# Cross attention: who adds the mask to which pair of heads, and one exponential a chunk

**Profile.** How to read it: one execution, slowest core, us unless ns; L and a number is a source line. 1 busy time by engine, 2 the same in 40 slices (tenths; PEclk the granted TensorE clock), 3 DMA queues, 4 the chain that set the end, 5 groups by cost and what they waited for, 6 DMA issues and landing times. The chain is left out here.

```text
span 2213.5 us, 28969 instructions
## 1 busy us (share of the span) xinstructions
PE 1742.1 (79%) x9640; PEld 837.7 (38%) x9640; DVE 1454.6 (66%) x3924; ACT 1140.5 (52%) x1434; POOL 826.1 (37%) x542
## 2 busy tenths in 40 slices
PE   5989747878878878888876755999999995299990
PEld 4556522222322232223222332433333324188880
DVE  6232449999999999999984744888898825111112
ACT  1221123878777878787886313666666670022220
POOL 3066042666566656666665521101001001500005
PEclk9999968999999999999998768999999996599995
DMA  5966164223322332232200296000000002155544
GB/s 157 119 224 220 42 212 118 76 76 99 97 72 73 104 92 71 74 106 81 74 25 8 84 136 80 21 18 18 9 18 9 1 2 84 56 182 189 189 142 119
DMA packets 136902, 197.98 MB, mean 89 GB/s; under 512 B 13921, under 2 KB 107497, under 8 KB 136766
## 3 DMA queue, kind: packets, MB, share of 16 engines
q1 hardware_dynamic: 132414, 185.20, 30.7%
q0 software_dynamic: 4352, 11.09, 1.6%
HBM read 157.73 MB, written 39.69 MB: 89 GB/s over the span
## 5 line engine op out<-in xcount | busy, mean ns | idle before, releaser
L590 PE MATMUL pT<-k_mem,qm_mem 115*128 115x400 bf16 (+5 forms) x1106 | 369.6, 350 | 121.7 <-DVE xnT L748 65.9
L615 PE MATMUL pS<-qm_mem,k_mem 115*128 115x512 bf16 (+2 forms) x1472 | 425.1, 368 | 3.2 <-ACT probsT_mem L693 1.1
L703 ACT ACTIVATE probsT_mem<-probsT_mem 128x1024 f32<-128x1024 f32 (+1 forms) x416 | 415.0, 1050 | 0.0
L748 DVE CUSTOM_DVE_ANT_0 pT<-pT,k_mem 128x400 f32<-128x400 f32 (+1 forms) x682 | 390.2, 599 | 28.5 <-PE pT L590 28.1
L630 PE MATMUL pV<-probsT_mem,v_aug 128*17 128x512 f32 (+4 forms) x2944 | 368.9, 573 | 13.6 <-ACT probsT_mem L703 12.2
L886 POOL TENSOR_TENSOR probsT_mem<-probsT_mem,x_mem 128x1024 f32<-128x1024 f32 x128 | 303.1, 2368 | 164.0 <-ACT probsT_mem L691 160.6
L693 ACT ACTIVATE probsT_mem<-pS 128x1024 f32<-128x1024 f32 (+3 forms) x320 | 273.1, 896 | 170.8 <-PE pS L618 88.3
L691 ACT ACTIVATE probsT_mem<-pS 128x1024 f32<-128x1024 f32 (+1 forms) x208 | 213.0, 1024 | 142.0 <-PE pS L615 139.6
L590 PEld LDWEIGHTS pT<-k_mem,qm_mem 115*128 115x128 bf16 x1106 | 100.8, 97 | 430.0 <-DVE xnT L748 209.3
L886 POOL TENSOR_TENSOR probsT_mem<-probsT_mem,xnT 128x1024 f32<-128x1024 f32 (+1 forms) x80 | 189.3, 2367 | 110.6 <-ACT probsT_mem L691 106.1
L590 PE MATMUL pM<-k_mem,qm_mem 115*128 115x400 bf16 (+5 forms) x558 | 195.8, 351 | 41.3 <-DVE xnT L748 34.0
(11 more groups left out here) (222 smaller groups left out, 2362.1 us busy)
## 6 DMA issues: line engine op xcount, KB each, us to landing
k_mem<-in_L_ffn_fc_w SPq DMA_DIRECT2D x32, 1024.0 KB, 8.2
k_mem<-mask SPq DMA_DIRECT2D x64, 400.5 KB, 3.2
k_mem<-mask SPq DMA_DIRECT2D x64, 400.0 KB, 3.2
k_mem<-in_mask_1x1xSxS_fk SPq DMA_DIRECT2D x16, 800.5 KB, 4.5
mask<-k_mem SPq DMA_DIRECT2D x16, 800.5 KB, 4.2
xnT<-mask SPq DMA_DIRECT2D x48, 256.0 KB, 3.0
qm_mem<-cq_parts SPq DMA_DIRECT2D x112, 64.0 KB, 2.9
k_mem<-fk_parts SPq DMA_DIRECT2D x28, 256.0 KB, 16.8
```

The source lines that it names most:

```text
L590: pe.matmul(y_bank(k)[:, 0:w], st.q[0:CROWS, n % 3, r, tq * P:(tq + 1) * P], st.keys[0:CROWS, GH * g + r, start:start + w], start=True, st ...
L615: mm = pe.matmul(pS[0:rows, r, 0:QB - off], st.keys[0:CROWS, GH * g + r, kt * P:kt * P + rows], st.q[0:CROWS, n % 3, r, off:QB], start=Tru ...
L703: act.activation(out, out, ACT.Exp, scale=-1.0).then_inc(st.probs, 1)
L748: dve.tensor_tensor_reduce(scores, scores, mask, 1.0, FAR, ALU.add, ALU.min, out)\
```

**Old kernel.**

- time, median of 3 runs: 2217.58 us (2214.72 to 2221.38)
- the profiled execution: 2215.19 us, span 2213.5 us
- busy over the span: TensorE, VectorE, ScalarE, GpSimd: 1742.1, 1454.6, 1140.5, 826.1 us
- cross attention: about 333 to 1210 us of the span
- in 333 to 1210 us, busy: TensorE, VectorE, ScalarE, GpSimd: 704.32, 800.42, 676.86, 534.02 us
- granted TensorE clock there: 0.98 of full speed

**Reference program.**

```python
def _L0_xattn_ref(v, k, q, mask, Wq, bq, Wk, bk, Wv, bv, Wo, bo):
    NEG_INF_SCALE = -1000000000.0                 # 16 heads, DEPTH 16
    qh = _split_heads(q @ Wq + bq)
    kh = _split_heads(k @ Wk + bk)
    vh = _split_heads(v @ Wv + bv)
    logits = jnp.einsum('bhqd,bhkd->bhqk', qh, kh) / jnp.sqrt(DEPTH)
    logits = logits + mask * NEG_INF_SCALE        # mask: [1, 1, 2048, 1601]
    attn = jax.nn.softmax(logits, axis=-1)
    out = jnp.einsum('bhqk,bhkd->bhqd', attn, vh)
    return out.transpose(0, 2, 1, 3).reshape(B, Sq, D_MODEL) @ Wo + bo

x = x + _L0_attn_ref(_layernorm(x), ...)
x = x + _L0_xattn_ref(ctx_1024, ctx_1024, _layernorm(x), mask_1x1xSxS2_fk1, ...)
x = x + _L0_ffn_ref(_layernorm(x), ...)
```

**Modification.** In stage B, `by_pool` says which pairs take the way over ScalarE's copy and GpSimd's addition. Before: pair 0 of each slot. After: pair 0 of each slot and pair 1 of the slots with slot % 3 == 1, in the first 15 blocks (195 slots, 65 of them with both pairs); in the last block (13 slots) neither pair, so that VectorE adds both. ScalarE takes one exponential of all four heads of a chunk (128 x 2048) instead of one for each pair, once both additions are done, and TensorE waits for one signal a chunk. The counts of additions that others wait for follow.

```diff
             def by_pool(self, slot, pair):
-                return pair == 0
+                if slot >= self.first[-2]:
+                    return False
+                return pair == 0 or slot % 3 == 1
...
-            def dve_count(self, slot):
-                return sum(not self.by_pool(s, 1) for s in range(slot + 1))
+            def dve_count(self, slot, pair):
+                return sum(not self.by_pool(s, p) for s in range(slot + 1) for p in range(2) if (s, p) <= (slot, pair))
...
                     elif slot:
-                        pe.wait_ge(st.dve_added, st.dve_count(slot - 1))
+                        pe.wait_ge(st.dve_added, st.dve_count(slot - 1, what))
...
-                    pe.wait_ge(st.probs, 2 * what + 2)
+                    pe.wait_ge(st.probs, what + 1 if st.masked else 2 * what + 2)
...
                 elif kind == "probs":
                     n, kt = st.chunk(what)
-                    for pair in (1, 0):
-                        out = st.probs_of[0:st.rows(kt), what % 4, 2 * pair:2 * pair + 2, :]
-                        if st.by_pool(what, pair):
-                            act.wait_ge(st.pool_added, st.pool_count(what, pair))
-                        else:
-                            act.wait_ge(st.dve_added, st.dve_count(what))
-                        act.activation(out, out, ACT.Exp, scale=-1.0).then_inc(st.probs, 1)
+                    out = st.probs_of[0:st.rows(kt), what % 4, :, :]
+                    act.wait_ge(st.pool_added, st.pool_count(what, 1))
+                    act.wait_ge(st.dve_added, st.dve_count(what, 1))
+                    act.activation(out, out, ACT.Exp, scale=-1.0).then_inc(st.probs, 1)
...
-                elif kind == "chunk" and what == 1 and st.masked and not st.by_pool(slot, 1):
+                elif kind == "chunk" and st.masked and not st.by_pool(slot, what):
...
-                    dve.wait_ge(st.scores, 2 * slot + 2)
-                    dve.tensor_tensor(st.probs_of[0:rows, slot % 4, 2:4, :], pS[0:rows, 2:4, :],
+                    pair = slice(2 * what, 2 * what + 2)
+                    dve.wait_ge(st.scores, 2 * slot + what + 1)
+                    dve.tensor_tensor(st.probs_of[0:rows, slot % 4, pair, :], pS[0:rows, pair, :],
                                       mask_turned(kt)[0:rows, :].unsqueeze(1).to_broadcast([rows, 2, QB]), ALU.add)\
                        .then_inc(st.dve_added, 1)
```

More of the change, by code:

```diff
@@ L676, in heads_act @@
                         last = st.first[NG * (what // KC) - 1] + kt
-                        act.wait_ge(st.dve_added, st.dve_count(last))
+                        act.wait_ge(st.dve_added, st.dve_count(last, 1))
                         act.wait_ge(st.pool_added, st.pool_count(last, 1))
```

**Estimate beforehand.** VectorE, busy 552.0 of 580 us, was taken to set the pace; 59 us less in the first 195 chunks and 5 in the last block made 64, lessened a little for block ends: 2157 us, 8 in 10 between 2136 and 2196.

**After the run.** The edit cost 1.4% of the run time.

| | before | after |
|---|---|---|
| time, median | 2218.90 us (2214.72 to 2221.38) | 2251.21 us (2244.59 to 2255.06) |
| ratio, 95% interval | | 1.0143 (1.0116 to 1.0170) |
| the profiled execution | 2215.19 us | 2248.46 us, span 2246.7 us |

A forecast was written before the change was run, and what follows sets the result against it.

The forecast's parts named there:

- VectorE sets the pace everywhere, so what it is relieved of is gained: First 195 chunks: VectorE sheds 1.22 us in 65 chunks; three chunks go from 12.2 to 11.3 us, 59 us less.
- GpSimd goes from 7.7 to 10.0 us for three chunks, ScalarE to 10.4, both under 12.2, so they fit; 0.3 us is lost in waits: Cross attention, three chunks: no engine passes VectorE's old load; ScalarE's wait for GpSimd's second addition adds 0.3 us.
- ScalarE's idle 105 us and the distance of two chunks absorb most of the rest: Moved chunks: ScalarE idles 104.9 us before copies in 550 us, probabilities are used two chunks later; most waiting is absorbed.
- The single exponential gives 0.2 to 0.3 us in three chunks: ScalarE, three chunks: one full-width exponential saves an instruction's fixed part of about 0.1 us, giving back roughly 0.2 to 0.3.
- The last block gives 5 us: Last block: ScalarE's copy goes from its 2.79 us a chunk, VectorE's additions, 2.44 us, lead; 13 x 0.35 = 5 us less.
- The way to the other side, 2235 us: 65 moved chunks: GpSimd's two additions, 4.74 us, delay ScalarE's copies and scores by 1.6 us, VectorE starves; slower 0.08.

**Why the prediction was wrong.**

**The main cause.** In every third chunk a second addition of GpSimd, 2.37 us, was put in series behind ScalarE's exponential and copy and ahead of the next exponential: 1.80 + 1.15 + 2.37 + 0.04 = 5.36 us from exponential to exponential, where VectorE's part had taken 1.22 us beside other work. With these additions cut to 0.72 us (the mask left off three quarters of their columns) and all else kept, the kernel took 2203.3 us (ratio to before 0.9959), where the changed kernel takes 2251.2 (1.0143); with these pairs left to VectorE, 2211.1 us (0.9952). So moving them cost about 40 us, and it is the length of the addition that costs them. The cut takes load off GpSimd as well as length out of the chain, and no run parts the two: in the middle of a block GpSimd too had only 0.26 to 0.56 us between additions. In the first 195 chunks VectorE's busy time fell by 51 us and its idle time rose by 89: 38 us slower.

Point by point:

- *VectorE sets the pace everywhere, so what it is relieved of is gained.* This step failed first. The forecast took a mean of 4.07 us a chunk, from 135 chunks in 550 us, as VectorE's pace. The mean hides several kinds of chunks: in the kernel before, most middle ones took 3.75 us, a few round the block's end 2.80 and 6.21, and blocks with the turning of the mask or the projection took 53.8 and 58.8 us in all where an ordinary one took 50.5. And even in the middle VectorE's load isn't the limit once it falls: with the short addition, when ScalarE hardly waited for GpSimd (5.3 us in 580), three chunks took 10.98 us against 11.27, a gain of 0.29 for 1.22 us of relief. VectorE gets the scores of the other orientation, whose minima it takes, from TensorE in TensorE's order, three banks ahead at most; the freed time lay beside TensorE's 1.05 us at the values, with no item there to take (idle 0.73 us). VectorE's addition had been filling a hole. A busy share of 95% was less of a limit than it looks, since some of the busy time was work that filled gaps.
- *GpSimd goes from 7.7 to 10.0 us for three chunks, ScalarE to 10.4, both under 12.2, so they fit; 0.3 us is lost in waits.* The busy times were about right, the wait was mis-sized: it measured 1.62 us in a moved chunk in the middle of a block, and ScalarE's waits for GpSimd came to 102 us, 1.6 for each of the 65 moved pairs. And GpSimd doesn't fit with room: its four additions and the hand-overs between them took 11.0 us in the middle of a block, all of three chunks, and still 10.6 when ScalarE copied the second pair ahead of its exponential. A mean load shows neither these hand-overs nor the latency of a loop through two in-order engines. That the middle of a block came out near the forecast, 11.0 against 11.3 us for three chunks, is luck: the time before was 11.27 there, not 12.2.
- *ScalarE's idle 105 us and the distance of two chunks absorb most of the rest.* They did not. The recovery is limited to 1.0 us a chunk (2.72 against 3.75), and where the chunk was a short one at the block's end, there is nothing to recover in: 2.80 became 5.35 us, and 6.21 behind it stayed 6.15. With the values three chunks behind the scores and the copy ahead of the exponential, the kernel still took 2245.0 us: it wasn't distance that lacked.
- *Not in the forecast at all: TensorE's clock.* In the first 195 chunks TensorE was at 1.2 GHz for 54.6 us, in 14 stretches, before for 6.8, in 2. Shortly ahead of each of the 14 stands a pause of TensorE, the longest of each 0.9 to 2.1 us, and ten of them lie at a block's end. The windows view of the changed kernel, with TensorE's granted clock third from the right:

```profile
725.00:742.00 17.00, 12.97 (x82) 4.09 (x82) 12.94 (x43) 15.26 (x14) 14.56 (x11) 1.00 0.25 74
742.00:745.40 3.40, 3.26 (x9) 0.99 (x8) 2.50 (x9) 1.88 (x4) 2.25 (x2) 0.50 0.00 0
```

  and TensorE ahead of it, waiting for GpSimd's split and for ScalarE's copy of the shifts, behind which VectorE idles 3.37 us:

```profile
738.92 0.61 PE L642 MATMUL pT<-ident_bf,xnT 128*3 128x128 bf16 x8 [0.84 <-POOL xnT L907]
...
741.21 0.39 PE L642 MATMUL pT<-ident_bf,xnT 128*3 128x128 bf16 x4 [1.46 <-ACT qm_mem L714]
...
742.08 0.58 DVE L748 CUSTOM_DVE_ANT_0 pT<-pT,k_mem 128x400 f32<-128x400 f32 x1 [3.37 <-PE pT L593]
```

  In that half-clock stretch the windows view has TensorE busy 3.26 of 3.40 us. Equal blocks with and without such a stretch differ by 1.2 to 1.4 us (50.5 and 51.9 in the kernel with these pairs left to VectorE), and blocks 1, 13 and 10 of the changed kernel, with one, two and three stretches' worth of half clock, took 51.9, 53.5 and 54.7 us. By that price the 48 us more of half clock are an estimated 17 to 20 of the 38 us. Ten executions each of two kernels with fewer moved pairs give 0.35 and 0.39 us for each us at half clock, which is 17 to 19. A kernel with extra matmuls for TensorE in its pauses, corrected for their own time, suggests nearer 15. Only this last run was aimed at the clock alone, and it needs a correction of 32 us, so how much the clock takes and how much the waits take directly stays open. Both come with the addition: when it was short, half clock was 19 us. The Trainium skill, in "TensorE: Matmul & The Clock Gate", "HAM oscillation — how this bites in real kernels", tells of a kernel in which TensorE's waits for data throttle it, so that the work after each wait starts at the slow clock. The trace agrees in that each of the 14 stretches follows a pause.
- *The single exponential gives 0.2 to 0.3 us in three chunks.* About right: start to start 1.80 us, where two took 1.90 (three chunks 0.3), but off the path; with it alone 787.1 us against 785.7 for the first 195 chunks.
- *The last block gives 5 us.* Right: 35.9 to 30.1 us for 13 chunks, VectorE's two additions following each other. The timeline of VectorE there in the changed kernel:

```profile
1206.90 8.15 DVE L766 TENSOR_TENSOR probsT_mem<-pS,x_mem 128x1024 f32<-128x1024 f32 x7
```

- *The way to the other side, 2235 us:* two additions outlast a chunk, the exponential waits for both, ScalarE holds up copies and scores, VectorE starves. That is what happened, with the 1.6 us that it named; its time was 16 us too low. The forecast named it and gave a slower kernel 8 in 100, for the belief that slack would absorb the wait.

**What to carry to other kernels.**

Before moving work off the busiest engine, look at what that engine would do in the freed time: if its next input comes from an engine that is itself in a fixed piece of work just then, the move frees nothing. Cost the receiving engine by the latency that it adds to the chain it joins and by its load with the hand-overs between its instructions, not by its mean load alone, and take the pace of the stretch (here 3.75 us) and not the mean over stretches of different limits (4.07 us). A change that puts pauses into TensorE's stream can pay twice, when the granted clock falls, so compare the clock of both kernels before explaining small differences.

**What the runs showed of the hardware.**

- Four `tensor_scalar` of 128x256 f32 on VectorE took 1.38 us with GpSimd idle for most of it, and 5.00 us when GpSimd's additions (128x1024 f32, 2.37 us each) ran beside them; the slowest single one took 2.44 us, not 0.41. VectorE's additions of PSUM and SBUF, which ran beside GpSimd's in both kernels, took 1.217 us in the mean before and 1.222 after. The Trainium skill, "GPSIMD Engine Reference", "Specifications", says that GpSimd's SBUF interfaces are shared with VectorE and contended by VectorE's instructions in a two-port mode or with two SBUF inputs, and the Trainium skill, "VectorE: DVE Perf Modes", "Mode 2×_2P — use both read ports for one tensor", that a `tensor_scalar` within SBUF can run in such a mode. The trace agrees: the `tensor_scalar` was slowed, the additions with one SBUF input weren't. No run here shows which mode an instruction ran in.
- On ScalarE an exponential of 128x2048 f32 took 1.91 us and its successor started after 1.80; after two of 128x1024 the next instruction started 1.90 us behind the start of the first.
- One us of TensorE at half clock cost this kernel some 0.35 to 0.4 us, an estimate from equal blocks and from ten executions each of two kernels.
